# Softmax reciprocals applied by GpSimd to the exponentials, a deeper attention pipeline, and sliced stage borders in a quantised feed-forward

**Profiler page.** How to read it: one execution, slowest core, us unless ns; L and a number is a source line. 1 busy time by engine, 2 the same in 40 slices (tenths; PEclk the granted TensorE clock), 3 DMA queues, 4 the chain that set the end, 5 groups by cost and what they waited for, 6 DMA issues and landing times.

```text
span 973.5 us, 17696 instructions
## 1 busy us (share of the span) xinstructions
PE 881.3 (91%) x5768; PEld 529.1 (54%) x5768; DVE 794.0 (82%) x1095; ACT 667.1 (69%) x1422; POOL 239.6 (25%) x251
## 2 busy tenths in 40 slices
PE   5689999999999999549999998999689999499998
PEld 5346666666666665324444443444234444388887
DVE  3768999999999999436666698999789999788884
ACT  2379999898999998313333488889599999333332
POOL 4543544455555332300000033333100000000000
PEclk9899999999999999869999999999989999799999
DMA  7000100010000000016766777888456665666771
GB/s 239 18 12 23 32 30 28 29 51 27 27 27 29 27 23 34 33 55 232 238 245 235 269 265 263 280 292 283 155 176 200 196 207 190 232 228 227 237 237 65
DMA packets 62128, 138.57 MB, mean 142 GB/s; under 512 B 22208, under 2 KB 33792, under 8 KB 61952
## 3 DMA queue, kind: packets, MB, share of 16 engines
q1 hardware_dynamic: 59600, 135.64, 40.9%
q0 software_dynamic: 2048, 2.10, 1.2%
q10 hardware_dynamic: 432, 0.22, 0.1%
HBM read 65.59 MB, written 68.16 MB: 137 GB/s over the span
## 4 chain that ended last, share of the span: by engine, by line
PE 34%; DMA 8%; ACT 4%; DVE 4%; issue 3%; POOL 2%; SPq 1%; DVEq 0%; POOLq 0%; ACTq 0%
PE ps_c L1538 21%; PE ps_c L1202 13%; DMA work<-gate_scratch 6%; POOL work L1296 2%; ACT work L1255 2%; ACT work L1258 2%; DVE big L1330 1%; ACT wgate_hl L1261 1%; DMA work<-level_scratch 1%; SPq L1115 1%; DVE big L1355 0%; DVE xq_hl L1399 0%; DMA work<-work 0%; DMA level_scratch<-work 0%; DVE wgate_hl L1337 0%
## 5 line engine op out<-in xcount | busy, mean ns | idle before, releaser
L1538 PE MATMUL ps_c<-xq_hl,wup_hl 128*128 (+1 forms) x1152 | 255.6, 382 | 14.8 <-ACT work L1258 8.3
L717 ACT ACTIVATE lg<-lg,row_max 128x128 f32<-128x128 f32 x512 | 198.0, 391 | 0.0
L1538 PEld LDWEIGHTS ps_c<-xq_hl,wup_hl 128*128 128x128 f16 x1152 | 111.9, 98 | 157.5 <-DVE amax L1325 11.9
L1202 PE MATMUL ps_c<-wdown_hl,work 128*128 128x256 f16 x1152 | 127.6, 275 | 7.5 <-DVE work L1406 7.5
L1538 PE MATMUL ps_c<-xq_hl,wgate_hl 128*128 (+1 forms) x576 | 127.0, 384 | 6.0 <-DVE xq_hl L1310 6.0
L1202 PEld LDWEIGHTS ps_c<-wdown_hl,work 128*128 128x128 f16 x1152 | 113.4, 99 | 21.7 <-issue 7.8
L1224 ACT COPY big<-ps_c 128x1536 f32<-128x1536 f32 x32 | 46.0, 1438 | 109.0 <-PE ps_c L1538 109.0
L1296 POOL TENSOR_SCALAR work<-work 128x1536 uint16<-128x1536 f32 x32 | 47.1, 1470 | 232.2 <-ACT work L1234 147.5
L1268 ACT CAST work<-xq_hl 128x1536 f16<-128x1536 int16 x32 | 47.1, 1472 | 81.9 <-DVE xq_hl L1399 81.9
L1538 PEld LDWEIGHTS ps_c<-xq_hl,wgate_hl 128*128 128x128 f16 x576 | 57.0, 99 | 75.9 <-DVE xq_hl L1310 6.3
L717 ACT ACTIVATION_READ_ACCUMULATOR lg<-lg,row_max 128x1 f32 x512 | 97.1, 190 | 0.0
(11 more groups left out here) (179 smaller groups left out, 1404.3 us busy)
## 6 DMA issues: line engine op xcount, KB each, us to landing
gate_scratch<-big SPq DMA_DIRECT2D x32, 768.0 KB, 3.3
work<-gate_scratch SPq DMA_DIRECT2D x32, 768.0 KB, 4.4
level_scratch<-work SPq DMA_DIRECT2D x32, 384.0 KB, 2.6
work<-level_scratch SPq DMA_DIRECT2D x32, 384.0 KB, 3.4
qu_scratch<-work SPq DMA_DIRECT2D x32, 384.0 KB, 2.5
xq_hl<-qu_scratch SPq DMA_DIRECT2D x16, 768.0 KB, 5.4
h_scratch<-big SPq DMA_DIRECT2D x16, 512.0 KB, 2.6
xq_hl<-h_scratch SPq DMA_DIRECT2D x16, 512.0 KB, 6.4
```

What stands on the lines that cost most here:

```text
L717: last = act.activation(lg[:, b, q, :], lg[:, b, q, :], ACT.Exp, bias=row_max[:, b, q:q + 1], accum_out=sums[:, b, q:q + 1])
L1202: last = pe.matmul(ps_c[b % 2][:, s // 2, s % 2 * DM:(s % 2 + 1) * DM], o_hl[:, b % 2, xh, k * GT + s * P:k * GT + (s + 1) * P], t["wdown" ...
L1538: last = pe.matmul(ps[:, f, :], w[:, wh, k, cols], xq[:, xh, k, tok], start=i == 0, stop=i == len(terms) - 1)
```

**Timings so far.**

| what | value |
|---|---|
| time, median of 3 runs | 973.87 us (972.28 to 975.23) |
| the profiled execution, its own time | 975.29 us |
| its span | 973.5 us, mean granted TensorE clock 0.967 |
| PE busy | 881.3 us (91%) |
| DVE busy | 794.0 us (82%) |
| ACT busy | 667.1 us (69%) |
| POOL busy | 239.6 us (25%) |
| attention slots | about 55 to 408 us; feed-forward from 420 us |
| level stage ends, up stage begins | about 692 to 703 us |
| down products | from 841 us |

**Computes.**

```python
h = emb_weight[bigram_hash(ids)] @ proj.T * scale                # 64 x 128 x 256
x = layernorm(h)
q, k, v = heads(x @ W_qk), heads(x @ W_v)
attn = softmax(q @ k.T * 64**-0.5 + conv[:, clip(j - i, -10, 10) + 10])
h = h + (attn @ v) @ W_out + b_out
x = act_qdq(layernorm(h))                                        # scale = max|x| / 32767
up, gate = act_qdq(x @ dq(w_up).T), act_qdq(x @ dq(w_gate).T)    # each scale over the tensor
gate = act_qdq(gate * fixed_qdq_u16(sigmoid(gate)))
h = h + act_qdq(gate * up) @ dq(w_down).T
```

**Change tried.** In the attention, GpSimd multiplies the exponentials of a sequence by the reciprocals of their sums, before they are transposed. TensorE's two transposes of the reciprocals, VectorE's copy that spreads them and its copy of the turned ones fall away; the multiplication of the head outputs becomes a copy. Transposes, their copy, the products with the values and the projection each come one slot later, and the logits have four buffers. Finished groups are no longer multiplied by their reciprocal standard deviation on GpSimd: that factor goes into the feed-forward's per-token scale of the input. In the feed-forward, the first levels of the up stage are loaded during the last group of the level stage (the buffers trade places for it), the first group of the down stage is made in six slices, the last output group is finished and stored in halves, TensorE's spreading of the product scale stands before the last third of a chunk instead of after it, and the first gate chunk starts on the high half of its input.

```diff
-        lg = sb("lg", [P, 2, H, P], F32)
+        lg = sb("lg", [P, 4, H, P], F32)
         row_max = sb("row_max", [P, 2, H], F32)
         pT = sb("pT", [P, 2, H, P], F32)
         sums = sb("sums", [P, 2, H], F32)
-        inv_sum = sb("inv_sum", [P, H], F32)
-        inv_wide = sb("inv_wide", [P, 2, H * DV], F32)
-        inv_T = sb("inv_T", [P, DT * P], F32)
+        inv_sum = sb("inv_sum", [P, 2, H], F32)
...
+                if is_seq(n - 4):
+                    wait(pe, h2_done, n - 4)
+                    pe.matmul(ps_y[:, 0:DM], eT[half(s), (q4 + 3) % 4, s // 2 * P:(s // 2 + 1) * P],
+                              a["pt"][half(s), :], start=True, stop=False)
+                if is_seq(n - 3) or front[1]:
+                    wait(pe, p_copied, n - 2)
+                if front[1]:
+                    front[1]()
                 if is_seq(n - 3):
-                    wait(pe, h2_done, n - 3)
-                    m = (s - 3) % GS
-                    pe.matmul(ps_y[:, 0:DM], eT[half(m), q4 if s > 2 else (q4 + 3) % 4, m // 2 * P:(m // 2 + 1) * P],
-                              a["pt"][half(m), :], start=True, stop=False)
-                if is_seq(n - 2):
-                    if s == 2:
+                    if s == 3:
 
                         pe.wait_ge(front_read, before(g, V) + 1)
-                    pe.wait_ge(p_copied, n - 1)
-                    if front[1]:
-                        front[1]()
-                    wait(pe, o_normed, n - 2)
-                    mix(s % 2, par if s > 1 else 1 - par, (s - 2) % GS).then_inc(mixed, 1)
-                if is_seq(n - 3):
-                    pe.wait_ge(o_normed, n - 2)
+                    wait(pe, o_copied, n - 3)
+                    mix((s + 1) % 2, par if s > 2 else 1 - par, (s - 3) % GS).then_inc(mixed, 1)
+                if is_seq(n - 4):
+                    pe.wait_ge(o_copied, n - 3)
                     for k in range(DT):
-                        last = pe.matmul(ps_y[:, 0:DM], oT[:, (s + 1) % 2, k * P:(k + 1) * P], a["wo"][:, k, :],
+                        last = pe.matmul(ps_y[:, 0:DM], oT[:, s % 2, k * P:(k + 1) * P], a["wo"][:, k, :],
                                          start=False, stop=k == DT - 1)
                     last.then_inc(projected, 1)
                 if front[2]:
                     front[2]()
-                if is_seq(n - 1):
-                    b = (s + 1) % 2
-                    pe.wait_ge(exped, n)
+                if is_seq(n - 2):
+                    pe.wait_ge(p_normed, n - 1)
                     if s == 2 and is_seq((g + 2) * GS):
                         pe.wait_ge(z_times_e, g + 3)
-                    wait(pe, p_copied, n - 1)
                     for q in range(H):
-                        last = pe.transpose(ps_p[:, q // HP, q % HP * P:(q % HP + 1) * P], lg[:, b, q, :], t["ident32"][:, :])
+                        last = pe.transpose(ps_p[:, q // HP, q % HP * P:(q % HP + 1) * P], lg[:, (s + 2) % 4, q, :],
+                                            t["ident32"][:, :])
                     last.then_inc(p_turned, 1)
-                if is_seq(n - 2):
-                    pe.wait_ge(widened, n - 1)
-                    for k in range(DT):
-                        last = pe.transpose(ps_o[:, (DT + k) * P:(DT + k + 1) * P],
-                                            inv_wide[:, s % 2, k * P:(k + 1) * P], t["ident32"][:, :])
-                    last.then_inc(inv_turned, 1)
...
-                if is_seq(n - 1):
-                    act.wait_ge(p_turned, n)
-                    wait(act, mixed, n - 2)
-                    act.copy(pT[:, b, :, :].rearrange("p (u q) j -> p u (q j)", u=2), ps_p[:, :, :]).then_inc(p_copied, 1)
+                if is_seq(n - 2):
+                    act.wait_ge(p_turned, n - 1)
+                    wait(act, mixed, n - 3)
+                    act.copy(pT[:, s % 2, :, :].rearrange("p (u q) j -> p u (q j)", u=2), ps_p[:, :, :]).then_inc(p_copied, 1)
...
-            def normalise_h2(G):
+            def centre_h2(G):
 
                 group = h2[:, bass.ts(G, GS), :]
                 mean = t["mean_var"][:, bass.ts(G, GS), 0].unsqueeze(2).to_broadcast([P, GS, DM])
-                rstd = t["rstd"][:, bass.ts(G, GS)].unsqueeze(2).to_broadcast([P, GS, DM])
+                pool.wait_ge(mv_moved, G + 1)
                 pool.wait_ge(h2_saved, (G + 1) * 16)
                 pool.sem_inc(carried, 1)
                 pool.tensor_tensor(group, group, mean, ALU.subtract).then_inc(centred, 1)
-                pool.wait_ge(centred, G + 1)
-                pool.wait_ge(rstd2_step, G * 2 + 2)
-                pool.sem_inc(carried, 1)
-                pool.tensor_tensor(group, group, rstd, ALU.mult).then_inc(normalised2, 1)
+
+            def normalise_p(n, s):
+                b4 = s % 4
+                pool.wait_ge(inverted, n + 1)
+                pool.tensor_tensor(lg[:, b4, :, :], lg[:, b4, :, :],
+                                   inv_sum[:, s % 2, :].unsqueeze(2).to_broadcast([P, H, P]), ALU.mult).then_inc(p_normed, 1)
...
-                if s == 3 and is_seq(n - 4):
-                    rstd_of_h2(g - 1)
-                    normalise_h2(g - 1)
+                        gather(1 - par, 2)
+                    if s == 3:
+                        gather(1 - par, 3)
+                if s == (0 if isinstance(g, int) and g >= NG else 1) and is_seq((g - 2) * GS):
+                    centre_h2(g - 2)
+                if s == 3 and is_seq((g - 2) * GS):
+                    rstd_of_h2(g - 2)
+                if is_seq(n - 1):
+                    normalise_p(n - 1, (s + 3) % 4)
...
-                    dve.wait_ge(inv_turned, n - 2)
-                    dve.tensor_copy(inv_T[:, :], ps_o[:, DT * P:2 * DT * P]).then_inc(inv_copied, 1)
-                    dve.wait_ge(inv_copied, n - 2)
-                    wait(dve, projected, n - 4)
-                    dve.tensor_tensor(oT[:, 1 - b, :], ps_o[:, 0:DT * P], inv_T[:, :], ALU.mult).then_inc(o_normed, 1)
+                if is_seq(n - 4):
+                    dve.wait_ge(mixed, n - 3)
+                    wait(dve, projected, n - 5)
+                    dve.tensor_copy(oT[:, b, :], ps_o[:, 0:DT * P]).then_inc(o_copied, 1)
                 if is_seq(n):
                     dve.wait_ge(scores, n + 1)
 
-                    wait(dve, p_turned, n - 1)
-                    dve.tensor_tensor(lg[:, b, :, :].rearrange("p (u q) j -> p u (q j)", u=2), ps_s[:, :, :],
+                    wait(dve, p_turned, n - 3)
+                    dve.tensor_tensor(lg[:, s, :, :].rearrange("p (u q) j -> p u (q j)", u=2), ps_s[:, :, :],
                                       a["bias"][:, :, :, :].rearrange("p u q j -> p u (q j)"), ALU.add).then_inc(biased, 1)
-                if is_seq(n - 2):
-                    dve.wait_ge(exped, n - 1)
-                    dve.reciprocal(inv_sum[:, :].rearrange("p (a u) -> p a u", u=2),
-                                   sums[:, b, :].rearrange("p (u a) -> p a u", u=2)).then_inc(inverted, 1)
                 if is_seq(n):
                     dve.wait_ge(biased, n + 1)
-                    dve.tensor_reduce(row_max[:, b, :], lg[:, b, :, :], AX_X, ALU.max, negate=True).then_inc(maxed, 1)
+                    dve.tensor_reduce(row_max[:, b, :], lg[:, s, :, :], AX_X, ALU.max, negate=True).then_inc(maxed, 1)
                 if s == 2 and is_seq((g + 2) * GS):
                     multiply_z(g + 2, par, ps_p)
-                if is_seq(n - 2):
-                    dve.wait_ge(inverted, n - 1)
-                    dve.tensor_copy(inv_wide[:, b, :].rearrange("p (h d) -> p h d", d=DV),
-                                    inv_sum[:, :].unsqueeze(2).to_broadcast([P, H, DV])).then_inc(widened, 1)
+                if is_seq(n - 1):
+                    dve.wait_ge(exped, n)
+                    wait(dve, p_normed, n - 2)
+                    dve.reciprocal(inv_sum[:, 1 - b, :], sums[:, 1 - b, :]).then_inc(inverted, 1)
...
-        lv_in = work[:, 0:2 * CW].bitcast(U16).rearrange("p (b n) -> p b n", b=2)
-        qu = work[:, 2 * CW:4 * CW].rearrange("p (b n) -> p b n", b=2)
+        qu = work[:, 0:2 * CW].rearrange("p (b n) -> p b n", b=2)
+        lv_in = work[:, 2 * CW:4 * CW].bitcast(U16).rearrange("p (b n) -> p b n", b=2)
...
+            def load_levels(m, ch):
+                sp.dma_start(lv_in[:, ch, :], lv_d[:, bass.ts(m, CW)]).then_inc(lv_loaded[ch], 16)
+
             def gate_group(g):
+                if is_last(g):
+                    sp.wait_ge(quant_even, NG)
+                    for ch in range(NCH):
+                        sp.wait_ge(lv_saved[ch], 16 * (NG - 1))
+                        load_levels(ch, ch)
...
+            def down_by_slices():
+
+                pe.wait_ge(u_magged, NM)
+                for k in range(FT):
+                    pe.wait_ge(o_low, k + 1)
+                    for s in range(GS):
+                        for xh, wh in ((0, 0), (1, 0), (0, 1)):
```

(136 more changed lines are left out.)

48 lines of the change are left out of this document (23 added, 25 removed).

**Forecast.** The prediction took the attention to be bound by a ScalarE-TensorE loop, with TensorE nearly full as well. Savings of 17 us there, 4.5 us for the levels' load, 3 and 1.5 us sum to 26 us: 948 us, between 937 and 962.

**After the run.** Change in run time: -2.7%.

The changed kernel takes 947.78 us (945.81 to 948.75, 4 runs) against 974.28 us for the kernel before: the ratio is 0.9728, 95% interval 0.9705 to 0.9751, about 26.5 us less.

| stretch, from the traces | before | after | difference |
|---|---|---|---|
| start to the first scores | 49.56 us | 51.13 us | +1.6 |
| first scores to the last statistics of the attention | 359.06 | 340.75 | -18.3 |
| from there to the first gate product | 17.78 | 17.12 | -0.7 |
| gate stage and level stage | 265.78 | 266.72 | +0.9 |
| end of the level stage to the first gating of the up stage | 10.66 | 5.67 | -5.0 |

The account below looks back on a forecast made before the run.

Parts of the forecast that it names:

- The loop: Attention: exponentials, TensorE's transposes, ScalarE's copy, next exponentials set the 5.45 us slot; transposing one slot later breaks it.
- TensorE's relief: Attention: dropping the reciprocals' transposes, 17.0 us of 240, takes about 0.33 us a slot off TensorE, to 5.02 us.
- GpSimd as the fullest engine: Attention: with a multiply in every slot GpSimd comes to 20.3 us a group, 5.07 us a slot.
- the slower kernel that was feared: Attention: GpSimd slows beside VectorE to 2.8 us a multiply, 23.9 us a group, 999 us; slower given 0.04.
- The slot: Attention: three engines meet near 5.0 us, unequal slots cost extra: 5.18 us, 0.27 less over 64 slots, about 17 us.
- The levels' load: Feed-forward: gating waits 4.84 us for the levels' load; loading earlier removes that, 4.5 us.
- The sliced first down group and the halved last store: Feed-forward, down stage and end: 3 us less, an estimate without a profile row.
- The passage from the attention to the feed-forward: Between attention and feed-forward: one GpSimd pass less, one drain slot more, 1.5 us less; an estimate without a row.

**Why the prediction's sum was right, and which of its steps missed.**

The kernel went from 974.28 to 947.78 us, and 948 us had been forecast. The main cause is the attention, which works in slots of one sequence, four to a group: the transposes of a sequence's exponentials moved one slot later, which broke a loop between ScalarE and TensorE. With all of the change kept and the loop alone put back by one wait, the kernel took 964.7 us, and its attention stage 358.2 us, against 359.1 before the change and 340.8 after it. By that the order is worth 17 of the 26.5 us. The loop that was put back is a little longer than the old one, though. The new order without TensorE's relief shortened the attention by 10.1 us, and from the old order with the relief (352.2 us) to the changed kernel it is 11.4 us. So the order is worth 10 to 17 us.

- **The loop (right).** The forecast read it from ScalarE: 21.4 us of waiting for the transposes in 44 slots, with only 4.97 us of work in a slot of 5.45. Exponentials, transposes, copy and the next exponentials held three slots of four at 5.28 to 5.34 us. With TensorE's two transposes and VectorE's two copies taken out of the kernel before, those three stayed at 5.28 to 5.33 us and the time fell only to 967.8 us. The fourth slot, of 5.80 us, was not held by the loop: its transposes started 0.4 to 0.8 us after the exponentials were ready, and in some groups TensorE waited there for VectorE, which the forecast had left out as no bound. With the same work taken out it fell to 5.38 us.
- **TensorE's relief (right in direction, too large by its price).** The two transposes of the reciprocals were priced at 0.33 us a slot. Two like ones added to the changed kernel raised TensorE's busy time by about 0.2 us a slot, lengthened the group of four slots from 20.54 to 21.04 us and the time to 955.0 us: 0.13 us a slot, 8 us by the groups, 7 by the time, where a third of a microsecond in each of 64 slots would have been 21 us. The attention stage shows how the parts add up: 6.9 us less with the relief alone, 10.1 us less with the new order and TensorE's old amount of work, 18.3 us less with both. So each part helped without the other, and together they gave little more than their sum.
- **GpSimd as the fullest engine (wrong).** With a multiply of 128x1024 in every slot the forecast had GpSimd occupied for 20.3 us a group and meeting the others at 5.07 us a slot. The multiply did take what a like one had taken (1900 ns against 1896; the slower kernel that was feared, with 2.8 us a multiply, didn't come). But in 220 us GpSimd was busy 180.3 and waited 19.6 for the reciprocals; without that wait it was occupied for 18.7 us a group, 4.67 us a slot, which is under TensorE's 4.93 us, so it was not the bound. It cost 6 to 8 us in another way. A copy of eight elements in each partition on VectorE, from SBUF to SBUF, ended only when the multiply had ended and took 681 ns in the mean instead of 172, once in four slots and right in TensorE's path (0.39 us). Written as a reduction, the same numbers took 0.16 us beside the multiply, and the kernel 941.1 us. The Trainium skill, "SBUF — State Buffer", section "Who interferes with whom", has a rule for this on trn2: of a copy in a 2-port mode and a GpSimd instruction, the one that starts first holds the shared pair of ports for its whole length and the other waits, and a reduction never contends. The traces agree with it, the copy ending 0.03 us behind the multiply in 15 of 15 cases; the mode in which it ran is not shown by a trace. The trace of before had shown the effect already: the spreading copy of 256 elements took 0.28 us alone and 0.80 us under one of GpSimd's passes.
- **The slot (right in size, partly by luck).** 5.18 us was forecast: TensorE at 5.02, GpSimd at 5.07, and a margin for slots of unequal content. It is 20.54 / 4 = 5.13 us, in slots from 4.75 to 5.67 us, with TensorE at 4.93. About 0.1 us of the 0.2 us above TensorE's work is the blocked copy, which the forecast didn't have; without it the slot is 5.04 us. What makes up the rest wasn't tried. 17 us were forecast for 64 slots, and the attention stage took 18.3 us less.
- **The levels' load (mis-sized).** For loading the first levels of the up stage early, 4.5 us were forecast from a wait of 4.84 us in one profiled execution. With the load put back late the wait was 1.71 us, the stretch from the level stage's last maximum to the up stage's first gating 2.3 us longer, and the time 950.0 us, not to be told apart from 947.8. The stretch of before was long since its store and load of levels took 8.7 us, where in another execution of the same code they took 6.4.
- **The sliced first down group and the halved last store, put at 3 us (mis-sized the other way).** The down stage and the end gave 4.1 us, and 5.0 us against another execution with the old down stage: the first products start 2.3 instead of 6.4 us after their scale, 0.86 us of it are given back in front of the second group, and the last addition and store take 3.4 us from their start instead of 4.7.
- **The passage from the attention to the feed-forward (mis-sized).** 1.5 us were forecast, 0.7 us came.

So the sum came closer than its terms, and that is luck. In this pair of traces, what the attention and the down stage gave beyond the forecast (1.3 and 1.1 us), 0.5 us more before the up stage and 1.2 us in the up stage stand against the 0.8 us missing in the passage and the 2.5 us by which the start and the gate and level stages were longer. The up stage's 1.2 us and the 2.5 us are differences between executions: with the old code those parts took 130.4 us, 51.2 us and 264.3 us in another execution, against 130.8, 51.1 and 266.7 in the changed kernel.

**What to carry to other kernels.**

Where two engines hand the same data back and forth inside a slot, add up the loop (work of both, and both hand-overs) and compare it, slot by slot, with the fullest engine's work: a relief of the engine stops at the loop in every slot that the loop holds. Here the relief alone gave 6.9 us, nearly all in one slot of four, the new order alone 10.1 us, and both 18.3 us. A new operation on GpSimd is priced by its own time and by the VectorE copies from SBUF to SBUF that would run beside it; look for short copies whose mean is several times what they take alone, and try another form for those. A wait on a transfer, read from one execution, is a sample: compare it in a second trace before it becomes a term.

**What the runs showed of the hardware that I had not expected.**

A VectorE copy of 128x8 f32 in SBUF took 172 ns with GpSimd free and 0.61 to 0.78 us when a 1.9 us GpSimd multiply was under way: it ended 0.03 us behind the multiply each time, so its cost was the rest of GpSimd's instruction. A copy of 128x256 took 0.28 us alone and ended 0.15 us behind one of GpSimd's passes of 1.9 us. A VectorE reduction over an axis of length one moved the same 128x8 in 161 ns beside the multiply. In the other direction nothing was seen: GpSimd's multiply had a mean of 1898 to 1900 ns in every kernel that had it in full. TensorE granted its full clock (1.00 in the rows, 2.4 GHz) in the stretches of the attention that were read, before and after.
